# Softmax sums by TensorE and layer-norm sums by ScalarE in a gated cross-attention and block-quantised FFN kernel

## What was changed

The probabilities are no longer divided by their sums before they are turned. TensorE multiplies the turned probabilities with ones into a second accumulator (`weigh_ones`), VectorE inverts the sums there in one instruction per batch and multiplies the weighed values with them (`divide_att`), and ScalarE adds the value bias after that. The exponentials no longer write their sums.

From slot 2 on, the mean and variance of a tile come from two ScalarE passes with an accumulator (`sum_x`: copy; `square_x`: square of x minus mean), with GpSimd between and after them (`mean_x`, `rstd_late`, which also makes the shift). Slots 0 and 1 and the attention rows keep VectorE's statistics.

The query bias goes into ScalarE's spread of q (in eight pieces instead of four) instead of a product with a row of ones. The output bias is added to x by four GpSimd DMAs (`add_bo`) instead of a product. Bias loads and placements are issued by ScalarE's queue instead of GpSimd's and SyncE's. The order of all engines' work is new; in it, the feed-forward products of slots 0 and 1 come ahead of most of the first batch's attention.

```diff
-                pe.wait_ge(probs_done, RB * b + BLOCKS.index(rb) + 1)
+                pe.wait_ge(exp_done, RB * b + BLOCKS.index(rb) + 1)
...
+            def weigh_ones(b):
+                pe.wait_ge(pT_sb, NU * (b + 1))
+                for c in range(KC):
+                    for half in range(2):
+                        for j in range(4):
+                            mm(den_ps[32 * j:32 * j + 32, c, :], ones_v[:, half:half + 2, :],
+                               probsT0[:, 8 * c + 2 * j + half, 0:CTX], start=(half == 0), stop=False)
+                    for half in range(2):
+                        for j in range(4):
+                            last = mm(den_ps[32 * j:32 * j + 32, c, P:CTX], ones_v[0:R1, half:half + 2, :],
+                                      probsT1[:, 8 * c + 2 * j + half, 0:R1], start=False, stop=(half == 1))
+                last.then_inc(den_mm, 1)
...
-                    last = mm(q_ps[:, c, :], bq_row[:, c * P:(c + 1) * P], ones_f[:, :], start=False, stop=True)
...
-                    mm(wo_ps[:, t, :], ones_f[:, 0:P], bo_rows[0:1, :], start=True, stop=False)
...
-                               ACT.Exp, bias=neg_max[:, b, rb, m:m + 1], accum_out=den[:, b, rb, m:m + 1])
+                               ACT.Exp, bias=neg_max[:, b, rb, m:m + 1])
...
-                for j in range(4):
-                    last = run(qdiag[:, :, :, j, :], q_ps[:, :, :].rearrange("p c (n r) -> p c n r", r=32), ACT.Copy,
-                               scale=query_mask[:, j:j + 1])
+                for c in range(KC):
+                    for j in range(4):
+                        last = run(qdiag[:, c, :, j, :], q_ps[:, c, :].rearrange("p (n r) -> p n r", r=32), ACT.Identity,
+                                   bias=bq_mask[:, c, j:j + 1], scale=query_mask[:, j:j + 1])
...
+            def sum_x(n):
...
+                run(xn[:, s % 2, t, :], xin[:, n, :], ACT.Copy, accum_out=x_sum[:, s % 2, t:t + 1]).then_inc(sum_done[s % 2], 1)
...
+            def square_x(n):
...
+                run(xn[:, s % 2, t, :], xin[:, n, :], ACT.Square, bias=x_mean[:, s % 2, t:t + 1],
+                    accum_out=x_square[:, s % 2, t:t + 1]).then_inc(square_done[s % 2], 1)
...
+            def mean_x(s):
...
+                nc.gpsimd.tensor_scalar(x_mean[:, s % 2, 0:k], x_sum[:, s % 2, 0:k], -1.0 / D, None, ALU.mult)\
+                    .then_inc(mean_x_done, 1)
...
+            def rstd_late(s):
...
+                nc.gpsimd.tensor_scalar(ve[:, s % 2, 0:k], x_square[:, s % 2, 0:k], 1.0 / D, EPS, ALU.mult, ALU.add)\
+                    .then_inc(ve_done, 1)
...
+                nc.gpsimd.tensor_tensor(rstd[:, s % 2, 0:k], ve[:, s % 2, 0:k], minus_half[:, 0:k], ALU.pow)\
+                    .then_inc(rstd_done, 1)
...
+                nc.gpsimd.tensor_tensor(shift[:, s % 2, 0:k], x_mean[:, s % 2, 0:k], rstd[:, s % 2, 0:k], ALU.mult)\
+                    .then_inc(shift_x_done, 1)
...
+            def add_bo(b):
+                pool.wait_ge(gbo_done, 1)
+                pool.wait_ge(rowsn_done, b + 1)
+                pool.dma_start(xin[:, ROWS_TILE[b]:ROWS_TILE[b] + 2, :], gated_bo[:, None, :].broadcast_to([P, 2, D]),
+                               accum_op=ALU.add).then_inc(bo_added[b], 16)
...
-            def scale_probs(b, i):
...
+            def invert_sums(b):
+                dve.wait_ge(den_mm, b + 1)
+                nc.vector.reciprocal(den_inv[:, :, :], den_ps).then_inc(den_inverted, 1)
+
+            def divide_att(b):
+                dve.wait_ge(att_mm, b + 1)
+                dve.wait_ge(den_inverted, b + 1)
+                tt(attT[:, b, :, P:P + CTX], att_ps, den_inv[:, :, :], ALU.mult).then_inc(att_divided, 1)
```

More of the change, by code:

```diff
@@ L77, in build @@
     IDLE = 1
+    BLANKS = 7
+    IDLE = 0
     Y_AFTER, Y_SPLIT = 9, 0
@@ L101, in build @@
         idle = sb("idle", [P, 512], BF16)
-        ones_f = sb("ones_f", [1, ROWS])
         wq_sb, wk_sb, wv_sb, wo_sb = (sb(n, [P, KC, D]) for n in ("wq_sb", "wk_sb", "wv_sb", "wo_sb"))
-        bk_sb, bv_sb = (sb(n, [P, KC]) for n in ("bk_sb", "bv_sb"))
-        bq_row = sb("bq_row", [1, D])
+        bk_sb, bv_sb, bq_sb = (sb(n, [P, KC]) for n in ("bk_sb", "bv_sb", "bq_sb"))
+        bq_mask = sb("bq_mask", [P, KC, 4])
         bo_rows, gated_bo = sb("bo_rows", [P, D]), sb("gated_bo", [P, D])
@@ L128, in build @@
         qdiag = sb("qdiag", [P, KC, RB, 4, 32])
-        neg_max, den, rden = (sb(n, [P, B, RB, 4]) for n in ("neg_max", "den", "rden"))
+        neg_max = sb("neg_max", [P, B, RB, 4])
         probs = sb("probs", [P, 4 * sum(KEYS)])
@@ L138, in build @@
         xn = sb("xn", [P, 2, MOST, D])
+        x_sum, x_mean, x_square = (sb(n, [P, 2, MOST]) for n in ("x_sum", "x_mean", "x_square"))
         x_amax, x_pow = sb("x_amax", [P, 2, MOST * XB]), sb("x_pow", [P, 2, MOST * XB], BF16)
@@ L173, in build @@
         x_in, ctx_rows_in = sems("x_in", len(SEGS)), sems("ctx_rows_in", 2)
-        wk_in, wq_in, wv_in, wo_in, bkv_in, bq_in, bo_in, gates_in, bias_in = (
-            sem(n) for n in ("wk_in", "wq_in", "wv_in", "wo_in", "bkv_in", "bq_in", "bo_in", "gates_in", "bias_in"))
+        wk_in, wq_in, wv_in, wo_in, bkv_in, bo_in, gates_in, bias_in = (
+            sem(n) for n in ("wk_in", "wq_in", "wv_in", "wo_in", "bkv_in", "bo_in", "gates_in", "bias_in"))
         w_in = sems("w_in", 4)
-        x1_in = sems("x1_in", len(SEGS))
+        x1_in, bo_added = sems("x1_in", len(SEGS)), sems("bo_added", B)
         stored = sems("stored", 2)
@@ L186, in build @@
             sem(n) for n in ("ctxT_tr", "ctxT_sb", "mean_mm", "mean_sb", "resm_mm", "res_done"))
-        a_bn_done, a_mv_done, a_ve_done, a_rstd_done, a_shift_done, rowsn_done, rowsT_tr, rowsT_sb = (
-            sem(n) for n in ("a_bn_done", "a_mv_done", "a_ve_done", "a_rstd_done", "a_shift_done", "rowsn_done", "rowsT_tr",
-                             "rowsT_sb"))
+        a_bn_done, a_mv_done, a_ve_done, a_rstd_done, a_shift_done, rowsn_done, bq_done, rowsT_tr, rowsT_sb = (
+            sem(n) for n in ("a_bn_done", "a_mv_done", "a_ve_done", "a_rstd_done", "a_shift_done", "rowsn_done", "bq_done",
+                             "rowsT_tr", "rowsT_sb"))
         k_mm, kT_sb, v_mm, v_sb, q_mm, qT_sb = (sem(n) for n in ("k_mm", "kT_sb", "v_mm", "v_sb", "q_mm", "qT_sb"))
@@ L192, in build @@
             sem(n) for n in ("score_mm", "max_done", "exp_done", "rden_done", "probs_done", "pT_tr", "pT_sb"))
-        att_mm, att_sb, wo_mm, resa_done = (sem(n) for n in ("att_mm", "att_sb", "wo_mm", "resa_done"))
+        att_mm, den_mm, den_inverted, att_divided, att_sb, wo_mm, resa_done = (
+            sem(n) for n in ("att_mm", "den_mm", "den_inverted", "att_divided", "att_sb", "wo_mm", "resa_done"))
         x1_done, mv_done, ve_done, rstd_done, shift_done, xn_done = (
@@ L225, in load_other_ctx, with load_bo @@
                     .then_inc(ctx_rows_in[1], 16)
+            def load_bo():
+                sp.dma_start(bo_rows[:, :], bo[None, :].broadcast_to([P, D])).then_inc(bo_in, 16)
             def load_w(u):
@@ L234, in load_square @@
                 sp.dma_start(a[:, :, :], source.rearrange("(c p) n -> p c n", p=P)).then_inc(arrived, 16)
[L236 to L241, removed]
             def turn_w(u):
@@ L305, in constants @@
                                         base=DH - 1, pattern=[[DH, 4]], channel_multiplier=-1).then_inc(const_done, 1)
-                for a, value in ((ones_b, 1.0), (ones_f, 1.0), (minus_half, -0.5), (eps, EPS)):
+                for a, value in ((ones_b, 1.0), (minus_half, -0.5), (eps, EPS)):
                     nc.gpsimd.memset(a[:, :], value).then_inc(filled, 1)
[L308 to L314, removed]
+                pool.wait_ge(filled, 7)
             def split_biases():
@@ L551, in _ @@
[L551 to L560, removed]
@@ new lines, in _ @@
+            turn_probs(2, 3); turn_probs(2, 4); turn_probs(2, 5); fc(18); turn_rows(3); weigh_ones(2); fc(19)
+            project_q(3); weigh_values(2); project_k(3); project_v(3); project_attention(2); scores(3, 0); fc(20)
+            scores(3, 1); fc(21); scores(3, 2); fc(22); scores(3, 3); proj(16); scores(3, 4); proj(17)
+            turn_probs(3, 0); proj(18); turn_probs(3, 1); proj(19); proj(20); proj(21); turn_probs(3, 2)
+            turn_probs(3, 3); fc(23); turn_probs(3, 4); fc(24); turn_probs(3, 5); fc(25); weigh_ones(3)
@@ L568, in _, with load_gates @@
             run = nc.scalar.activation
+            def load_gates():
+                for g, source in enumerate((g_xattn, g_ffn)):
+                    act.dma_start(gates[:, g:g + 1], source[None, :].broadcast_to([P, 1])).then_inc(gates_in, 16)
             def load_wv():
@@ L573, in load_columns, with load_rows, place_biases @@
             def load_columns():
-                for g, source in enumerate((g_xattn, g_ffn)):
-                    act.dma_start(gates[:, g:g + 1], source[None, :].broadcast_to([P, 1])).then_inc(gates_in, 16)
```

(97 more changed lines are left out.)

182 lines of the change are left out of this document (75 added, 107 removed).

## The computation

```python
# x: (4, 1024, 256); ctx: (4, 154, 256); attention on 512 rows as reshaped heads, H = 16, depth 16
x = x + tanh(g_xattn) * attention(layernorm(x), ctx, ctx)      # softmax(q k / 4, masked) v, then Wo and bo
x = x + tanh(g_ffn) * ffn(layernorm(x))
# ffn: h = gelu(quant(x) @ quant(w_fc).T + b_fc); y = quant(h) @ quant(w_proj).T + b_proj
# quant: blocks of 32 along K share a power of two, mantissas rounded to 3 bits
def layernorm(x, eps=1e-5):
    m = mean(x); v = var(x)
    return (x - m) / sqrt(v + eps)
# mask: query i sees key j only if i >= j - 154 + 1024; all other rows see the mean of the values
```

## Where the time went without the edit

| what | value |
|---|---|
| time, median of three (lowest to highest) | 225.57 us (223.94 to 226.43) |
| the profiled execution, its span | 225.06 us, 223.3 us |
| busy: TensorE matmul | 177.8 us (80%) |
| busy: VectorE | 196.4 us (88%) |
| busy: ScalarE | 128.8 us (58%) |
| busy: GpSimd | 35.9 us (16%) |
| granted TensorE clock, mean | 0.881 of full |
| chain of waits: VectorE, TensorE, issue, ScalarE | 34%, 28%, 12%, 9% |

### Profiler output for the unedited kernel

The page is one execution under the profiler, slowest core; times in us unless marked ns, Lnnn a source line. Parts: engine busy times, 40 slices in busy tenths (PEclk is TensorE's granted clock), DMA queues, the critical chain, the costliest instruction groups (busy, mean ns, idle before and its releaser), DMA issues.

```text
span 223.3 us, 3826 instructions
## 1 busy us (share of the span) xinstructions
PE 177.8 (80%) x1269; PEld 112.0 (50%) x1269; DVE 196.4 (88%) x447; ACT 128.8 (58%) x367; POOL 35.9 (16%) x65
## 2 busy tenths in 40 slices
PE   7544659987298999769999983999997899909743
PEld 2222457544164755546675562565666455505522
DVE  7459696899988999999998999995599999899981
ACT  2201355779999645669836969763398953511200
POOL 7073114243037000202004100000200000300000
PEclk9885556999679999958999999699999999976978
DMA  4994946986861955752330454270042455226673
GB/s 107 253 359 106 226 146 119 188 167 141 143 156 48 155 118 141 115 124 48 109 81 1 93 143 95 48 189 3 0 98 47 94 144 141 47 47 164 144 165 118
DMA packets 62223, 26.99 MB, mean 121 GB/s; under 512 B 48243, under 2 KB 61915, under 8 KB 62203
## 3 DMA queue, kind: packets, MB, share of 16 engines
q1 hardware_dynamic: 58026, 23.45, 43.5%
q0 software_dynamic: 3072, 3.02, 8.8%
q10 hardware_dynamic: 1104, 0.27, 0.5%
HBM read 8.11 MB, written 4.19 MB: 55 GB/s over the span
## 4 chain that ended last, share of the span: by engine, by line
DVE 34%; PE 28%; issue 12%; ACT 9%; DMA 7%; POOL 7%; SPq 2%; DVEq 0%; POOLq 0%; ACTq 0%
DVE h_amax L898 6%; PE fc_ps L526 5%; DVE hqi L916 5%; ACT probs L645 4%; DVE hq L925 4%; DMA proj_rest<-in_L_ffn_b_proj 4%; PE fc_ps L524 3%; PE upper L507 3%; DMA xin<-in_x 2%; DVE neg_max L804 2%; DVE probs L822 2%; DVE xqi L884 2%; POOL rstd L344 2%; PE y_ps L543 2%; PE lower L443 2%
## 5 line engine op out<-in xcount | busy, mean ns | idle before, releaser
L679 ACT ACTIVATE h<-fc_ps 128x512 f32<-128x512 f32 x64 | 38.2, 633 | 27.5 <-PE fc_ps L526 27.2
L543 PE MATMUL y_ps<-wprojT,hqT 128*128 128x256 bf16 x256 | 38.1, 299 | 7.7 <-DMA hqT<-hq 7.7
L916 DVE TENSOR_TENSOR hqi<-h,h_inv 128x1024 int16<-128x1024 f32 x32 | 39.1, 1222 | 0.0
L526 PE MATMUL fc_ps<-wfcT,xqT 128*128 128x512 bf16 x128 | 39.1, 386 | 0.0
L898 DVE TENSOR_REDUCE h_amax<-h 128x32 f32<-128x1024 f32 x32 | 39.0, 1218 | 0.0
L543 PEld LDWEIGHTS y_ps<-wprojT,hqT 128*128 128x128 bf16 x256 | 26.7, 106 | 15.5 <-DMA hqT<-hq 9.8
L524 PE MATMUL fc_ps<-bias,ones_b 96*128 96x512 bf16 x64 | 25.2, 393 | 3.2 <-ACT h L679 3.1
L925 DVE TENSOR_TENSOR hq<-hqi,h_pow 128x1024 bf16<-128x1024 int16 x32 | 22.1, 689 | 0.0
L342 POOL TENSOR_TENSOR ve<-mv,eps 128x4 f32<-128x4 f32 (+1 forms) x9 | 5.5, 611 | 101.6 <-DVE mv L846 101.6
L669 ACT ACTIVATE xn<-xin,shift,rstd 128x256 f32<-128x256 f32 x32 | 16.9, 609 | 5.3 <-DVE shift L852 5.3
L526 PEld LDWEIGHTS fc_ps<-wfcT,xqT 128*128 128x128 bf16 x128 | 12.8, 100 | 12.5 <-issue 1.1
(11 more groups left out here) (137 smaller groups left out, 340.2 us busy)
## 6 DMA issues: line engine op xcount, KB each, us to landing
xin<-in_x SPq DMA_DIRECT2D x8, 256.0 KB, 4.0
xin<-in_x SPq DMA_DIRECT2D x4, 512.0 KB, 4.8
xin<-res_mean POOLq DMA_DIRECT2D x4, 512.0 KB, 6.4
out<-result SPq DMA_DIRECT2D x8, 256.0 KB, 2.4
out<-result SPq DMA_DIRECT2D x4, 512.0 KB, 3.2
wfc_raw<-in_L_ffn_w_fc SPq DMA_DIRECT2D x2, 512.0 KB, 9.4
wproj_raw<-in_L_ffn_w_proj SPq DMA_DIRECT2D x2, 512.0 KB, 11.7
xin<-res_mean POOLq DMA_DIRECT2D x3, 256.0 KB, 4.5
```

What stands on the lines that cost most here:

```text
L526: last = mm(fc_ps[i][:, :], xqT[:, s % 2, KC * t + c, :], wfcT[:, 4 * i:4 * i + 4, c, :], start=False, stop=(c == KC - 1))
L543: last = mm(y, hqT[:, n % TBUF, c, :], wprojT[:, c, :], start=False, stop=(c == HC - 1))
L679: run(h[:, n % HBUF, i * HALF:(i + 1) * HALF].rearrange("p (n w k) -> p n k w", w=BLK, k=PAIR), fc_ps[i][:, :].rearrange("p (n k w) -> p n ...
L916: tt(pairs(hqi[:, n % 2, :]), pairs(h[:, n % HBUF, :]), over_block(h_inv[:, n % HBUF, :]), ALU.mult)\
```

## Timing with the edit

The kernel now needs 1.1% more time.

The changed kernel takes 227.61 us (median of 20 runs, 224.46 to 229.51), the kernel before 224.88 us (median of 20, 223.30 to 229.69). The ratio is 1.0106, 95% interval 1.0075 to 1.0137: about 1.1% slower, where 213.5 us had been forecast. Both kernels have some slower executions, more than 1.5% above their fastest; the ratios leave these out, so they are not quotients of the medians, and the profiled execution of the changed kernel (228.46 us) is such a one.

What follows compares the result with a forecast made beforehand. VectorE, busy 196 of 223 us, was taken as the bound; losing 28 us alone would give near 198 us. With ScalarE limiting attention stretches and TensorE's 178 us capping, 12 us gain was counted: 213.5 us, range 203 to 225.

Steps and rivals of the forecast that it cites:

- The 28 us that VectorE should lose: VectorE, whole kernel: statistics, aggregates, small reciprocals, shifts and scaling removed, four reciprocals and multiplications added; net about 28 us less.
- somewhat under half: Whole kernel: of the 28 us VectorE loses, somewhat under half, 12 us, was expected as gain in time.
- ScalarE as the new limit: Attention stretches, first 40 to 80 us: ScalarE, about 26 us busier (129 to 155), becomes the limit and delays gelu, thus TensorE.
- the rival named: ScalarE's ordered queue stalls on sums, gelu comes late, expected 12 us plus some 4 lost: 230 us; slower by over 1%: 0.13.
- TensorE even: TensorE, whole kernel: weighing of ones costs 8.4 us, dropped bias products gave 10 us, so its load stays even.

## Looking back

### Why the prediction was wrong

**What the time is made of.** The main cause of the 1.1% is what came along with the two halves: the new order of the queues and the bias moves. With both kinds of sums put back, these alone take 231.55 us against 223.79, 3.5% more (interval 3.0 to 4.0). By an estimate from the traces up to 1.1 of these points lie in the way the old work was put back by hand, so 2.4 remain. As measured, the two halves of the change win back 2.3% (1.0106 / 1.0347), by that estimate nearer 1.3. The step of the prediction that failed is this term, put at nothing without a reason: it priced the halves and gave the order no price at all; it read the old stretches as if the work would stay where it was.

**The 28 us that VectorE should lose.** Added up by durations, VectorE's instructions lost 24.9 us (233.04 to 208.16), not far from the forecast. In busy time, which counts overlaps once, the loss is 9.6 us (196.4 to 186.8). So two things were mis-sized. The reciprocal of 128x308 was put at 0.5 us by its size and takes 2.08, 6.3 us over four. And the removed instructions were counted by their durations, though instructions overlap: in the kernel before a 0.42 us statistic was followed by the next instruction after 0.34 us, and a row of four aggregates of 0.16 us took 0.37 us together. The overlap on VectorE fell from 36.6 us to 21.4. With the old sums in the new order it is 29.2 us: there the same work is no longer by durations (231.5 against 233.0), yet busy time is 5.9 us longer (202.3). The traces show a reason: an instruction that directly follows the one whose result it waits for does not overlap it. By the semaphores in the traces there are 15 such pairs in the kernel before, 60 with the old sums in the new order (20 of them from putting the scaling back), 33 with the whole change. At 0.12 us a pair, 45 pairs more are 5.4 us by estimate; no run moved them apart to test it.

**The step from busy time to time.** Counting on "somewhat under half" of the relief failed. VectorE's idle time grew from 27 to 40 us, because fixed queues wait for each other. In the one stretch from 60 to 80 us it stood for 9.2 us: TensorE's queue waited for a hidden tile's turn by DMA, and the ones product and the reciprocal behind it came late. No single repair closed the longest wait of that stretch, 6.9 us: it was 6.5 us with ScalarE's passes left out, 6.0 with the output-bias DMAs left out, and 5.8 us, then for gelu, with the sums' work taken off the attention's way.

**ScalarE as the new limit.** The load was near the forecast by durations (25.2 us instead of 26; 18.5 in busy time), but the role was not. With both passes left out, all their waits kept, the time falls only 1.6%. With passes and waits gone and the statistics back on VectorE, it does not fall: 1.0179 to the kernel before, against 1.0106. So the rival named, stalls of ScalarE's queue up to 230 us, came near the time for another reason: by luck.

**TensorE even.** Right: 177.8 before, 177.5 after, at a mean granted clock of 0.881 and 0.879, so the clock did not make the difference. But this needs the dropped bias products: with the sums by TensorE alone in the old order it goes to 186.8 us and the kernel is 1.9% slower (interval 0.8 to 3.0, from two executions). In the new order that half measures as a gain of 1.6% (1.0347 to 1.0179), of which the hand-placed scaling may be up to 1.1 points. Whether the sums by TensorE pay is open.

**What each remaining cost is worth.** Taken out of the changed kernel one at a time, the four accumulating DMAs of the output bias gave 1.4%, the excess of the reciprocals 1.3%, ScalarE's passes 1.6%; taking the ones product, reciprocal and division off the way of the attention, with the work kept, gave 0.4%, not clear of noise. None of these alone holds the end.

**What stays open.** How the 3.5% divide is not shown. The output-bias DMAs account for perhaps 1.4 points, by the run without them, and the hand-placed scaling for up to 1.1 by the estimate above; the rest would be the order. The bias moves by themselves in the old order gave 225.68 us once and 230.07 to 231.50 three times, against 224.93: that supports neither side, and the bias moves remain a rival. Traces show the first attention's normalised rows 8 us later (36.5 against 28.4 us), its residual 8 us later (89.4 against 81.4 us), and the last batch's residual again 8 us later (196.5 against 188.3 us). That this delay is the cause was only argued; no run moved it alone.

### What to carry to other kernels

When a change brings a new order of in-order queues, price the order by itself: keep the old instructions and run the new order alone, for it can outweigh the instructions. When you put instructions into a queue by hand, put none directly behind the one it waits for: here that cost 0.12 us each time on VectorE, in the very runs that were to price the order. Relief of an engine that is 88% busy is worth what the queues let it start sooner; here 9.6 us less busy time went with 13 us more idle time. Count removed short instructions by the distance of their starts, not by their durations.

### What the runs showed of the hardware

A VectorE reciprocal is dear per element: 2.08 us for 128x308 and 0.178 us for 128x4, so 6.3 ns for each further element of a partition, while the multiplication of the same 128x308 took 0.472 us in all. The Trainium skill's page "VectorE: DVE Perf Modes", in its section on the fixed hardware budget, says that reciprocal runs as an iterative divide with a repeat count of 8. The trace agrees in kind, the reciprocal taking 4.4 times as long as the multiplication of the same tile; the count itself no run here shows.

Most of VectorE's neighbouring instructions overlap in the trace, but not those of which one waits for the one directly before it. After a reciprocal of 128x4 (0.18 us) an instruction that did not need it started 0.09 us after the reciprocal's start, a scaling that waited for it 0.20 us after.

After TensorE's wait of 3.41 us for the turned tile, its eight products of 128x256 took 1.89 us at a granted clock of 0.50 (1.2 GHz); eight at 58.39 us had taken 1.04 us at 1.00 (2.4 GHz). The clock had fallen before that wait: it was 0.50 from 63.61 us on, after TensorE had been busy for 1.33 of the 3.65 us before. It is no effect of the change: in the kernel before, the eight products at 61.58 us took 1.89 us at 0.50 as well.
